# A recurrent 1024-channel convolution over 48 rows: POOL's row waited for later and computed a step ahead upward, and two products of the third output group moved forward

**Profile.** How to read it: one execution, slowest core, us unless ns; L and a number is a source line. 1 busy time by engine, 2 the same in 40 slices (tenths; PEclk the granted TensorE clock), 3 DMA queues, 4 the chain that set the end, 5 groups by cost and what they waited for, 6 DMA issues and landing times.

```text
span 379.6 us, 27172 instructions; the slowest of 8 cores (376.2 to 379.6 us)
## 1 busy us (share of the span) xinstructions
PE 336.1 (89%) x12196; PEld 325.1 (86%) x12196; DVE 260.7 (69%) x1027; ACT 199.6 (53%) x547; POOL 156.6 (41%) x383
## 2 busy tenths in 40 slices
PE   0034599999999999999999999999999999999996
PEld 0023379999999999999999999999999999999996
DVE  2668876666667666666666776777777677777776
ACT  2069815556555555555555545555555555455552
POOL 2049545454454544545555423323322333233231
PEclk9999999999999999999999999999999999999999
DMA  7999700000000000000000000000000000010001
GB/s 195 332 342 318 251 3 6 0 1 0 0 0 2 1 0 0 1 0 0 2 1 0 10 31 32 21 32 31 28 26 31 31 23 31 31 32 21 31 31 34
DMA packets 10104, 18.60 MB, mean 49 GB/s; under 512 B 1248, under 2 KB 7776, under 8 KB 9696
## 3 DMA queue, kind: packets, MB, share of 16 engines
q1 hardware_dynamic: 9936, 18.35, 15.0%
q10 hardware_dynamic: 144, 0.00, 0.0%
HBM read 13.64 MB, written 4.72 MB: 48 GB/s over the span
## 4 chain that ended last, share of the span: by engine, by line
PE 64%; DVE 11%; DMA 8%; POOL 5%; issue 5%; SPq 3%; ACT 3%; DVEq 0%; POOLq 0%
PE bank L796 61%; DMA far<-x_far 8%; DVE total L691 4%; DVE parts L668 3%; POOL added L460 3%; DVE risen L696 3%; ACT parts L558 2%; PE bank L765 2%; SPq L314 2%; POOL scales L364 1%; SPq L308 1%; DVE powers L682 1%; POOL shifts L366 1%; SPq L311 1%; POOL added L452 0%
## 5 line engine op out<-in xcount | busy, mean ns | idle before, releaser
L796 PE MATMUL bank<-parts,w_lo 128*128 128x48 f16 x6016 | 282.0, 183 | 6.0 <-DVE parts L668 5.9
L796 PE MATMUL bank<-parts,w_hi 128*128 128x48 f16 x6016 | 277.8, 183 | 0.2 <-issue 0.2
L796 PEld LDWEIGHTS bank<-parts,w_lo 128*128 128x128 f16 x6016 | 210.6, 96 | 11.0 <-DVE parts L668 8.6
L796 PEld LDWEIGHTS bank<-parts,w_hi 128*128 128x128 f16 x6016 | 211.1, 96 | 0.3 <-issue 0.3
L691 DVE TENSOR_REDUCE total<-bank 128x72 f32<-128x144 f32 (+1 forms) x282 | 81.8, 290 | 73.1 <-PE bank L796 36.5
L515 ACT ACTIVATE bank<-seeds,scales 128x432 f32<-128x432 f32 x94 | 57.7, 614 | 14.4 <-POOL scales L364 14.4
L460 POOL TENSOR_SCALAR added<-rows,scales 128x192 f32<-128x192 f32 x47 | 27.5, 585 | 59.1 <-DVEq L727 57.5
L558 ACT ACTIVATE parts<-risen,shifts 128x72 f16<-128x72 f32 (+1 forms) x69 | 24.0, 348 | 36.8 <-DVE risen L696 35.5
L558 ACT ACTIVATE parts<-rows,shifts 128x72 f16<-128x72 f32 (+1 forms) x72 | 25.1, 348 | 34.1 <-DVE rows L696 32.1
L558 ACT ACTIVATE parts<-risen,unscale 128x72 f16<-128x72 f32 (+1 forms) x69 | 24.0, 348 | 31.6 <-DVE risen L696 31.6
L558 ACT ACTIVATE parts<-rows,unscale 128x72 f16<-128x72 f32 (+1 forms) x69 | 24.0, 348 | 30.6 <-DVE rows L696 30.6
(11 more groups left out here) (120 smaller groups left out, 223.3 us busy)
## 6 DMA issues: line engine op xcount, KB each, us to landing
x<-x_own SPq DMA_DIRECT2D x3, 1536.0 KB, 21.2
out<-x SPq DMA_DIRECT2D x48, 96.0 KB, 1.6
w_raw<-w_t SPq DMA_DIRECT2D x8, 512.0 KB, 10.6
far<-x_far SPq DMA_DIRECT2D x7, 576.0 KB, 30.1
far<-x_far SPq DMA_DIRECT2D x3, 192.0 KB, 19.6
bias_sb<-bias ACTq DMA_DIRECT2D x1, 4.0 KB, 5.7
```

The source lines that it names most:

```text
L796: done = pe.matmul(acc(t, o), weights(w, o, k), moving(t, k), start=False, stop=(kg == GROUPS - 1 and w is w_hi and k == K - 1 and o == BO ...
```

**Starting point.**

| what | us |
|---|---|
| median of 3 runs | 380.39 (380.18 to 380.64) |
| the profiled execution, its own time | 381.43 |
| span of its slowest core, core 0 | 379.6 |
| spans of the 8 cores | 376.2 to 379.6 |
| TensorE busy (matmul) | 336.1 (89%), 12196 instructions |
| VectorE busy | 260.7 (69%) |
| ScalarE busy | 199.6 (53%) |
| POOL busy | 156.6 (41%) |

**Reference program.**

```python
x = x + conv(group_norm(x))          # x: (4, 1024, 48, 48) f32, group norm over 32 groups

def conv(fea, W, b):                 # Wm = W[:, :, 4, 0], 1024 x 1024
    def step(carry, x):
        new = relu(einsum('oc,ncw->now', Wm, carry) + b) + x
        return (new, new)
    xs = moveaxis(fea, 2, 0)                               # 48 rows
    _, ys = scan(step, xs[0], xs[1:])                      # 47 steps down
    down = concatenate([xs[:1], ys])
    _, ys2 = scan(step, down[-1], down[:-1], reverse=True) # 47 steps up
    return moveaxis(concatenate([ys2, down[-1:]]), 0, 2)
```

**Patch.** Three things: the wait for POOL's row moves from before the reduction of group 0 to before its lift; in the upward half POOL makes the row of step t + 1 where it made that of step t; and of the products of the third output group, the two with the low weights and input block 0 are issued right behind those of input group 0 with output groups 0 and 1, ahead of all that read input group 1.

```diff
-ORDER = (((0,), (0, 1)), ((1,), (0,)), ((2,), (0,)), "ready 0",
+ORDER = (((0,), (0, 1)), "ahead", ((1,), (0,)), ((2,), (0,)), "ready 0",
          ((1,), (1,)), ((2,), (1,)), "ready 1", "norm",
          ((0,), (2,)), ((1,), (2,)), ((2,), (2,)), "ready 2")
@@ POOL
                 pool.wait_ge(window_open, t)
                 if t < DOWN:
                     normalise(t)
-                else:
-                    rescale(t)
+                if DOWN <= t + 1 < STEPS:
+                    rescale(t + 1)
@@ VectorE
             def add_terms(t, g):
 
                 dve.wait_ge(acc_ready, count(t, g))
-                if g == 0:
-                    dve.wait_ge(added_ready, t + 1)
                 dve.tensor_reduce(total[:, blocks(g), :], by_term(t % 2, g), AXIS.X, ALU.add).then_inc(total_ready, 1)
 
             def lift(t, g):
 
                 dve.wait_ge(total_ready, count(t, g))
+                if g == 0:
+                    dve.wait_ge(added_ready, t + 1)
                 dve.scalar_tensor_tensor(out=scaled_state(t + 1, g), in0=total[:, blocks(g), :], scalar=0.0, in1=added[:, t % 2, blocks(g), :],
                                          op0=ALU.max, op1=ALU.add).then_inc(state_ready, 1)
@@ TensorE
+            def product(t, w, k, o):
+                return pe.matmul(acc(t, o), weights(w, o, k), moving(t, k), start=False,
+                                 stop=(w is w_hi and k == K - 1 and o == BOUNDS[group_of(o) + 1] - 1), skip_group_check=True)
+
             def products(t, kg, og, waited):
...
                         for o in range(BOUNDS[og], BOUNDS[og + 1]):
-                            done = pe.matmul(acc(t, o), weights(w, o, k), moving(t, k), start=False,
-                                             stop=(kg == GROUPS - 1 and w is w_hi and k == K - 1 and o == BOUNDS[og + 1] - 1),
-                                             skip_group_check=True)
+                            if (w is w_lo and k == 0 and og == GROUPS - 1):
+                                continue
+                            done = product(t, w, k, o)
...
@@ multiply
+                    elif piece == "ahead":
+                        for o in range(BOUNDS[GROUPS - 1], K):
+                            product(t, w_lo, 0, o)
```

**Forecast.** The prediction took TensorE to bound the whole loop, with POOL's late row delaying every second upward step. From 380.4 us it took 4.8 us for the upward pairs and 0.3 us at the turn: 375.3 us, range 374.6 to 377.0.

**After the run.** The edit saved 3.7% of the run time.

The kernel takes 366.13 us (median of 4 runs, 366.05 to 368.08) beside 380.51 us (380.18 to 381.21) for the kernel before: a ratio of 0.9634 (95% interval 0.9604 to 0.9664), 14.4 us less. The forecast was 375.3 us, range 374.6 to 377.0. The sign was right, the size nearly three times too small.

What follows compares the result with a forecast made beforehand.

Steps and rivals of the forecast that it cites:

- the pace of TensorE: Downward stretch: 26.2 ns a matmul, 6.72 us for two steps, taken as TensorE's limit for the upward half too.
- The room of group 0: Group-0 chain: parts end 1.29 us after their reduction began, while 60 products behind "ready 0" last 1.57 us.
- The upward gain: Upward half: a pair of steps falls from 6.93 to 6.72 us, 0.21 us on 23 pairs, 4.8 us.
- The turn: Step at the turn: POOL's row still comes late, but the reduction no longer follows it; 0.3 us more gained.
- The two products, counted as nothing: Moving two products ahead of "ready 0" delays group 0 by 52 ns, gives group 1 52 ns; both have room.
- The feared 52 ns: Way to no gain: group-0 chain lacks room, 52 ns paid in all 94 steps, 4.9 us; slower 0.04.
- the first of two ways: Upward half: POOL's row made a step earlier; the second way is the wait placed behind the 0.32 us reduction.
- the slowing that the forecast named as a way to no gain: POOL's multiplication under group 0's reduction slows VectorE a little; with the 52 ns, ends at 380.8 us; slower 0.04.

**Why the forecast had the direction right and the size wrong.**

**The main cause.** Of the 14.4 us, about 10 come from the wait for POOL's row, moved from before VectorE's 0.31 us reduction of group 0 to behind it: with that alone the kernel took 370.66 us beside 380.83 us for the kernel before. POOL's row had been late in every second step of both halves, the even ones, and TensorE started the next steps 0.165 us (downward) and 0.390 us (upward) late, at the start of the odd ones; these holes fell to 0.043 and 0.046 us. (A hole is what the distance of two product starts has over 25.3 ns, mean on core 0.) The rest comes from the two products moved ahead, together with the row. The products cover the 0.05 us that TensorE waited for input group 1 in every second step, and shorter waits around it. With the wait moved they brought 2.4 us without the early row (370.66 to 368.29 us) and 4.4 us with it (370.52 to 366.13 us).

**The step that failed: the pace of TensorE.** The forecast took the pace of the downward stretch, 26.2 ns a matmul and 6.72 us for two steps, as TensorE's own limit, because TensorE was busy for 139.42 of 140.00 us there. It was no limit: two steps now take 6.545 us, and an upward even step 3.249 us, from the last product of the step before to its own last, 25.4 ns for each of its 128 products. The same 140 us window holds 5499 matmuls in place of 5334. A hole of up to 0.16 us between the starts of two matmuls is invisible as idle time, since each matmul's record lasts 183 ns while its successor may start 25 ns later. The weight loads' busy time told more, 137.17 of 140 us before and 139.96 after. The Trainium skill (Perfetto Trace Analysis, section Identifying the Most-Contended Engine) says that the share of time in which matmuls are busy is no good measure of how close the engine is to its limit, and names MFU (the share of the peak rate of arithmetic) and the busy share of LDWEIGHTS, the weight loads, as the ones to use. The trace agrees as far as the weight loads showed more, with 2.83 us of weight-load idle where the matmuls showed 0.58. But even that is less than the 4.2 us of further matmuls which the window took in.

**The room of group 0, which was not there.** The forecast set the 1.29 us from the start of the reduction of group 0 to the end of its parts against the 1.57 us of the 60 products behind "ready 0", and saw room. It left out 0.22 us from the start of the last product before "ready 0" to the reduction, and 0.06 us from the end of the parts to the next step's first product. With them the chain took 1.57 to 1.58 us in the kernel after (means on core 0), while at 25.3 ns a start TensorE covers the same stretch in 61 x 25.3 ns = 1.54 us. So the ends of the even steps are now paced by group 0 about as much as by TensorE.

**The downward half was left out.** The forecast counted nothing in the steps before the turn. POOL's row was late there in every second step as well: the reduction came 0.19 us later behind TensorE's bank than after the change (0.41 and 0.22 us). The row of the trace that the forecast read downward, a reduction released by TensorE, was of an odd step, in which POOL is not late. A row made by `normalise` is late for the same reason as one made by `rescale`: it queues behind the placing of the new scales. By mean step lengths on core 0 the change took 4.4 us off the 46 downward steps behind the first (23 x 0.133 + 23 x 0.059) and 9.6 us off the 47 upward ones, the turn among them (24 x 0.353 + 23 x 0.050).

**The upward gain, mis-sized at 0.21 us a pair of steps.** It was the difference of the two halves' paces, and measured 0.39 us (6.93 to 6.55 us). The mechanism, POOL off the chain of group 0, was right; what it was compared with still had POOL in it.

**The turn, 0.3 us.** The forecast gave this much for the one step at the turn, where POOL's row is still late but the reduction no longer follows it. Right in size: the step went from 3.898 to 3.556 us, and to 3.599 us with the wait alone.

**The two products, counted as nothing.** The forecast said that group 1 gains 52 ns which it does not need. It did need them: TensorE waited 0.051 us for group 1 in every even step, another hole too short to see as idle. Alone the products brought nothing (381.36 us beside 380.83 us), because the late row set the next start anyway and took the gain back; with the wait moved they brought 2.4 to 4.4 us. The feared 52 ns in all 94 steps did appear as longer start holes where POOL was late, but in exchange for the group-1 hole, so the time never rose clear of noise.

**The row a step ahead.** The forecast named POOL's early row upward as the first of two ways that take POOL off the chain. With the wait moved and the products in their old place it brought nothing (370.66 and 370.52 us); with the products ahead too it brought 1.4 us in the trace and 2.2 us by the medians (368.29 and 366.13 us). Without the early row the lift upward came 0.06 us later behind its reduction in both cases; the 52 ns of the two products in their old place, behind "ready 0", hid that, and once they are ahead nothing does. Alone, with the old wait, it closed most of the upward hole and brought 7.2 us (373.60 us). The wait and the row are two cures for one late row upward; only the wait is a cure downward.

**What stays open.** A hole of 0.045 us still stands at the odd starts after the change. About 0.03 us of it is the chain of group 0, by the 1.57 and 1.54 us above. But with the wait moved and the products in their old place, where there is 0.05 us more room, the hole is as long, and the parts are ready 0.11 to 0.12 us before the product that reads them, where elsewhere TensorE starts 0.06 us behind them. Something else holds TensorE there. Each odd step is the first in a pass of the loop of TensorE's program, and TensorE's semaphore instruction at the head of a step (L816) is recorded 0.11 us before the first product of an odd step and 0.44 us before that of an even one. That points to the pass of the loop, but no kernel without the loop was run, so it is not shown. Of the 2.2 us of the row, 0.8 us is not seen in the loop of core 0 and may be the spread of runs.

**What to carry to other kernels.**

Take a pipelined TensorE's pace from the starts of its matmuls, or from their number in a window, and not from busy time: 139.42 busy us of 140 hid 3% of lost work. Before another stretch serves as the floor, look whether the suspected wait stands in it too; here VectorE's timeline showed it. A wait belongs at the first instruction that reads what it waits for, and a small reordering is to be judged with the larger wait gone, as its gain (0, 2.4 or 4.4 us here) depends on whether that wait sets the next start.

**What the runs showed of the hardware.**

- At a granted clock of 1.00 (2.4 GHz) products of 128x128 weights and 48 columns, each with a new weight load, start 25.4 ns apart on average in the steps without a start hole (3.249 us for 128), while each is recorded with 183 ns, and its weight load with 96 ns. So a hole between starts shows as idle time of the matmuls only from 0.16 us on, and of the weight loads from 0.07 us on.
- POOL's 192-element multiplication beside VectorE's work took 0.49 us in one place of the step and 0.68 us in another, where it ran beside VectorE's 192-element addition of the output row (no run separates the two):

```profile
302.18 0.68 POOL L460 TENSOR_SCALAR added<-rows,scales 128x192 f32<-128x192 f32 x1 [2.26 <-DVEq L727]
302.23 0.42 DVE L709 SCALAR_TENSOR_TENSOR x<-risen,scales,x 128x192 f32<-128x192 f32 x1
```

That is the kernel after. Its VectorE reduction of group 0 beside POOL's row kept the 0.31 us of the kernel before, so the slowing that the forecast named as a way to no gain did not appear in it:

```profile
305.98 0.50 POOL L460 TENSOR_SCALAR added<-rows,scales 128x192 f32<-128x192 f32 x1
...
306.18 0.31 DVE L689 TENSOR_REDUCE total<-bank 128x72 f32<-128x144 f32 x1 [0.24 <-PE bank L788]
```
